# Loop boundary, attention sums, look-ups, last result and the order of one head's scores rearranged

**Profile.** One profiled execution on the slowest core, in us unless ns is written; L12 is line 12 of the kernel. 1 busy time (PEld: TensorE's weight loads), 2 busy tenths in 40 slices (PEclk: granted clock), 3 DMA queues, 4 the chain that ended last, 5 costly groups with the idle time before them and its releaser, 6 DMA issues.

```text
span 873.7 us, 20552 instructions
## 1 busy us (share of the span) xinstructions
PE 829.1 (95%) x6592; PEld 738.1 (84%) x6592; DVE 584.8 (67%) x1670; ACT 519.3 (59%) x1349; POOL 665.4 (76%) x602
## 2 busy tenths in 40 slices
PE   7899999999999999999999999999999989899997
PEld 4777888898879897988888888888898878799997
DVE  8886776767776777676766777676767766733332
ACT  5777665656565756676666656565666555633332
POOL 5999979977897879787978798869977899423323
PEclk9999999999999999999999999999999999999999
DMA  7400010000100010001000100010000000001112
GB/s 243 140 2 2 7 63 2 1 6 13 50 1 5 1 62 1 0 6 62 2 0 6 62 1 0 6 54 8 0 6 13 13 2 1 14 26 29 40 40 61
DMA packets 20987, 22.94 MB, mean 26 GB/s; under 512 B 1888, under 2 KB 18624, under 8 KB 20928
## 3 DMA queue, kind: packets, MB, share of 16 engines
q1 hardware_dynamic: 20928, 22.33, 8.0%
HBM read 15.76 MB, written 2.11 MB: 20 GB/s over the span
## 4 chain that ended last, share of the span: by engine, by line
PE 62%; DVE 18%; issue 9%; ACT 6%; POOL 3%; DVEq 1%; DMA 0%; ACTq 0%; POOLq 0%
PE pj L1028 8%; PE pj L1030 8%; PE pj L1029 8%; PE cb L1203 5%; PE sx L1028 4%; PE sx L1029 4%; PE sx L1030 4%; PE cb L1215 3%; PE tr L1264 3%; DVE att L909 3%; ACT att_mem L622 2%; DVE delta L887 2%; DVE mem L872 2%; PE sx L1086 2%; DVE sig L823 2%
## 5 line engine op out<-in xcount | busy, mean ns | idle before, releaser
L377 POOL TENSOR_SCALAR hit<-idx_now,small 128x544 f32<-128x544 int32 x128 | 275.5, 2153 | 9.4
L383 POOL TENSOR_TENSOR w_acc<-w_acc,hit 128x272 f32<-128x272 f32 x256 | 200.0, 802 | 13.2
L622 ACT ACTIVATE att_mem<-cb,small 64x128 f32<-64x128 f32 x256 | 92.7, 362 | 51.0 <-DVE small L880 44.8
L1028 PE MATMUL pj<-xT_hi,w_hi 128*128 128x512 f32 x254 | 110.9, 437 | 0.1
L887 DVE SCALAR_TENSOR_TENSOR delta<-cb,small,vb 64x128 f32<-64x128 f32 x256 | 89.8, 351 | 25.6 <-ACT att_mem L622 12.2
L1029 PE MATMUL pj<-xT_lo,w_hi 128*128 128x512 f32 x254 | 100.3, 395 | 0.0
L1030 PE MATMUL pj<-xT_hi,w_lo 128*128 128x512 f32 x254 | 100.1, 394 | 0.0
L483 ACT ACTIVATE v<-pj 128x512 f32<-128x512 f32 x64 | 38.0, 596 | 97.3 <-PE pj L1030 96.7
L476 POOL TENSOR_TENSOR hT_lo<-h_f,hT_hi 128x512 fp32r<-128x512 f32 x24 | 32.4, 1356 | 77.3 <-ACT hT_hi L483 77.3
L1215 PE MATMUL cb<-mem,sig 128*128 128x129 f32 x512 | 78.3, 290 | 11.5 <-DVE mem L872 10.8
L1215 PEld LDWEIGHTS cb<-mem,sig 128*128 128x128 f32 x512 | 64.7, 192 | 28.7 <-DVE mem L872 16.0
(11 more groups left out here) (155 smaller groups left out, 2382.2 us busy)
## 6 DMA issues: line engine op xcount, KB each, us to landing
idx_now<-looked SPq DMA_DIRECT2D x8, 272.0 KB, 2.4
looked<-w_acc SPq DMA_DIRECT2D x8, 272.0 KB, 2.4
xn<-in_L_attn_x SPq DMA_DIRECT2D x4, 512.0 KB, 6.3
w_raw<-in_L_attn_Wk SPq DMA_DIRECT2D x8, 256.0 KB, 2.9
w_raw<-in_L_attn_Wq SPq DMA_DIRECT2D x8, 256.0 KB, 3.2
w_raw<-in_L_attn_Wv SPq DMA_DIRECT2D x8, 256.0 KB, 3.6
xn<-in_L_attn_Wo SPq DMA_DIRECT2D x1, 2048.0 KB, 8.3
x_in<-in_L_attn_x SPq DMA_DIRECT2D x16, 128.0 KB, 2.6
```

What stands on the lines that cost most here:

```text
L377: nc.gpsimd.tensor_scalar(hit[:, k % 2, :], idx_now[:, :], float(k), lut_bc[:, k:k + 1], ALU.is_equal, ALU.mult).then_inc(hit_done, 1)
L383: done = nc.gpsimd.tensor_tensor(w_acc[:, cols], w_acc[:, cols], hit[:, k % 2, cols], ALU.add)
L622: nc.scalar.activation(att_mem[to, h, seg - 1, :], cb[h][rows, b * V1:b * V1 + DK], ACT.Copy, scale=r_den[rows, h, b:b + 1])\
L1028: mm(out_, a_hi, b_hi, start=first, stop=False)
```

**Old kernel.**

- median of 3 executions: 878.1 us
- lowest of them: 876.57 us
- the profiled execution: its own time: 875.49 us
- its span in the profile: 873.7 us
- TensorE busy: 829.1 us (95%)
- VectorE busy: 584.8 us (67%)
- ScalarE busy: 519.3 us (59%)
- GpSimd busy: 665.4 us (76%)
- granted TensorE clock: 0.997 of full speed

**Reference program.**

```python
def step(carry, seg):                       # one segment of 64 tokens, per head
    mem, z = carry
    qq, kk, vv = seg
    sigma_q = jax.nn.elu(qq) + 1.0
    scores = jnp.einsum('bhsk,bhtk->bhst', qq, kk) / scale
    scores = jnp.where(causal_mask, scores, -jnp.inf)
    att_dot = jax.nn.softmax(scores, axis=-1) @ vv
    att_mem = sigma_q @ mem / (sigma_q @ z)
    sigma_k = jax.nn.elu(kk) + 1.0
    delta = vv - sigma_k @ mem / (sigma_k @ z)
    mem_new = mem + jnp.einsum('bhsk,bhsv->bhkv', sigma_k, delta)
    z_new = z + sigma_k.sum(axis=-2, keepdims=True).transpose(0, 1, 3, 2)
    att = beta * att_mem + (1.0 - beta) * att_dot
    out = att.reshape(Bsz, SEG, H * DV) @ Wo
    return ((mem_new, z_new), out)
...
gate = xn @ lut[gate_idx].T; up = xn @ lut[up_idx].T      # 688 wide
g = silu((silu(gate) * up) @ lut[down_idx].T)
return x + s * g                                          # s: the attention's output
```

**Patch.** Six things change:

- GpSimd's look-up: the first "hit" of a turn is computed ahead of the clearing of w_acc; the indices of the next turn are loaded once the last "hit" is computed, and no longer after w_acc has been stored; the clearing of w_acc waits for that store (not in the first turn).
- VectorE: a step's end (the low part of the turned attention, the next block's sigma) becomes a function of its own, and the end of the step with t = 0 stands at the head of the loop's body instead of its end.
- VectorE, in all steps: `att_sum(0)`, `applied_last(0)`, `att_sum(1)`, `applied_last(1)` in turn, where before both sums stood ahead of both `applied_last`. `softmax_max` of head 0 stands no longer between the two `applied_last`.
- VectorE, in steps with odd t: the products `pv(1, 0)` are read ahead of `sigma(w, 1 - par, 3)`, and `softmax_max` of head 0 stands ahead of `pv(1, 1)`.
- Steps with odd t (and the first): TensorE computes head 1's scores ahead of the last fill, and with odd t ScalarE takes head 0's exponentials ahead of emptying that fill.
- The last block's second half of the result is computed, activated, multiplied, added and stored in two quarters; the second quarter of it uses the bank tr1.

```diff
--- before.py
+++ after.py
@@ -304,10 +304,10 @@
                 sp.wait_ge(vb_done, n * 2 * NB)
                 sp.wait_ge(beta_done, n)
                 load_beta(n)
+                sp.wait_ge(hit_done, n * LUT)
+                indices_in(n)
                 sp.wait_ge(acc_done, n * (LUT + 1))
                 sp.dma_start(looked_f[:, bass.ds((n - 1) * LW, LW)], w_acc[:, :]).then_inc(looked_out, 16)
-                sp.wait_ge(looked_out, n * 16)
-                indices_in(n)
             sp.wait_ge(acc_done, NHP * (LUT + 1))
             sp.dma_start(looked_f[:, (NHP - 1) * LW:NW], w_acc[:, :]).then_inc(looked_out, 16)
 
@@ -323,18 +323,21 @@
                     for k in range(NP):
                         sp.dma_start(x_in[:, i * NP + k, :], rows(x, t, i, k)).then_inc(x2_loaded, 16)
 
-            def store(t):
-                for i in range(QB):
+            def store(t, last=False):
+                for i in range(1 if last else QB):
                     sp.wait_ge(y_done, t * QB + i + 1)
                     for k in range(NP):
                         sp.dma_start(rows(out, t, i, k), g_out[:, i, k, :]).then_inc(stored, 16)
+                for k in range(NP if last else 0):
+                    sp.wait_ge(y_done, t * QB + 1 + k + 1)
+                    sp.dma_start(rows(out, t, 1, k), g_out[:, 1, k, :]).then_inc(stored, 16)
 
             load_x(0)
             with sp.Fori(0, NB - 1) as t:
                 store(t)
                 sp.wait_ge(stored, 16 * TPB * (t + 1))
                 load_x(t + 1)
-            store(NB - 1)
+            store(NB - 1, last=True)
             sp.wait_ge(stored, 16 * TPB * NB)
 
 
@@ -368,14 +371,18 @@
                 nc.gpsimd.tensor_tensor(w_lo[:, i, :], w_raw[:, i, :], w_hi[:, i, :].bitcast(fp32), ALU.subtract)\
                   .then_inc(w_lo_done, 1)
 
-            def look_up(n, k):
+            def look_up(n, k, first_turn=False):
 
                 if k == 0:
                     pool.wait_ge(idx_now_in, n * 16 + 16)
+                    nc.gpsimd.tensor_tensor(spare[:, 0:1].bitcast(i32), idx_now[:, 0:1], idx_now[:, 0:1], ALU.subtract)
+                nc.gpsimd.tensor_scalar(hit[:, k % 2, :], idx_now[:, :], float(k), lut_bc[:, k:k + 1],
+                                        ALU.is_equal, ALU.mult).then_inc(hit_done, 1)
+                if k == 0:
+                    if not first_turn:
+                        pool.wait_ge(looked_out, n * 16)
                     nc.gpsimd.tensor_tensor(w_acc[:, :].bitcast(i32), idx_now[:, :], idx_now[:, :], ALU.subtract)\
                         .then_inc(acc_done, 1)
-                nc.gpsimd.tensor_scalar(hit[:, k % 2, :], idx_now[:, :], float(k), lut_bc[:, k:k + 1],
-                                        ALU.is_equal, ALU.mult).then_inc(hit_done, 1)
 
                 pool.wait_ge(acc_done, n * (LUT + 1) + k + 1)
                 pool.wait_ge(hit_done, n * LUT + k + 1)
@@ -410,7 +417,7 @@
                 k = 0
                 for t in range(NB):
                     for _ in range((5, 4, 4, 0)[t] if last else 3 if t != NB - 2 else 2):
-                        look_up(hp, k)
+                        look_up(hp, k, first_turn)
                         k += 1
                     pool.wait_ge(acc_done, hp * (LUT + 1) + k + 1)
                     if first_turn and t == 1:
@@ -664,11 +671,14 @@
                         wo_store(hp * NP + t // 2 - 1, hp, t // 2 - 1, sx[0])
                     else:
                         wo_store(hp * NP - 1, hp - 1, NP - 1, sx[0])
+                if front and t % 2:
+                    softmax_exp(u + 1, 0)
                 fill(5)
                 if swap:
                     split_hi(hp + 1, V_)
                 if front:
-                    softmax_exp(u + 1, 0)
+                    if t % 2 == 0:
+                        softmax_exp(u + 1, 0)
                     attT(0)
                     if front2:
                         fill_out(u + 2, 0, False)
...
@@ -916,13 +929,6 @@
                     dve.wait_ge(pv_read, 4 * u + 2 * h + 2)
                     nc.vector.tensor_tensor(att[:, h, 1:3], att[:, h, 1:3], att_mem[:, h], ALU.add).then_inc(att_done, 1)
 
-                def attT_rest(h):
-
-                    dve.wait_ge(attT_hi_out, 2 * u + h + 1)
-                    nc.vector.tensor_tensor(runs(attT_lo[:, :, :], t, h), in_runs(tr[h]),
-                                            runs(attT_hi[:, :, :].bitcast(fp32), t, h), ALU.subtract)\
-                        .then_inc(attT_out, 1)
-
                 def other(fills):
                     if not front:
                         weights_rest(fills)
@@ -935,37 +941,55 @@
                     sigma(w, 1 - par, 1)
                 other((1, 2))
                 applied(1)
-                other((3,))
                 pv(0, 0)
                 mem_add(1)
+                other((3,))
                 if front:
                     sigma(w, 1 - par, 2)
                 other((4,))
                 applied(2)
                 pv(0, 1)
                 mem_add(2)
+                with_wo = t % 2 == 0
+                if not with_wo:
+                    other((5,))
+                    pv(1, 0)
                 if front:
                     sigma(w, 1 - par, 3)
-                other((5,))
-                pv(1, 0)
+                if front and not with_wo:
+                    softmax_max(w, 0)
+                if with_wo:
+                    pv(1, 0)
                 pv(1, 1)
 
                 for h in range(HU):
                     att_sum(h)
-                with_wo = t % 2 == 0
-                for h in range(HU):
                     applied_last(h)
-                    if front and h == (1 if with_wo else 0):
-                        softmax_max(w, 0)
+                if front and with_wo:
+                    softmax_max(w, 0)
                 if front:
                     softmax_max(w, 1)
+            def step_end(hp, t, last=False):
+                u = hp * NB + t
+                par = t % 2
+                front = not (last and t == NB - 1)
+                w = u + 1
+
+                def attT_rest(h):
+
+                    dve.wait_ge(attT_hi_out, 2 * u + h + 1)
+                    nc.vector.tensor_tensor(runs(attT_lo[:, :, :], t, h), in_runs(tr[h]),
+                                            runs(attT_hi[:, :, :].bitcast(fp32), t, h), ALU.subtract)\
+                        .then_inc(attT_out, 1)
+
                 for h in range(HU):
                     attT_rest(h)
                     if h == 0 and not (last and t >= NB - 2):
                         sigma(w + 1, par, 0)
                     if not front:
                         hidden(0, h)
-                other(range(NFT_GU, NFT))
+                if not front:
+                    weights_rest(range(NFT_GU, NFT))
 
             sigma(0, 0, 0, first=True)
             normalise(1)
@@ -990,22 +1014,33 @@
             sigma(1, 1, 0)
             step(0, 0, first=True)
             with dve.Fori(0, NHP - 1) as hp:
+                step_end(hp, 0)
                 for t in range(1, NB):
                     step(hp, t)
+                    step_end(hp, t)
                 step(hp + 1, 0)
+            step_end(NHP - 1, 0, last=True)
             for t in range(1, NB):
                 step(NHP - 1, t, last=True)
+                step_end(NHP - 1, t, last=True)
...
@@ -1140,11 +1175,11 @@
                 pe.wait_ge(ft_out, 1 if j == 0 else NFT_GU - 1)
                 gate_up(0, j, (0,))
 
-            def down(t):
+            def down(t, last=False):
                 pe.wait_ge(ft_out, NFT)
                 pe.wait_ge(g_done, t * 2 + 2)
 
-                for i in range(2):
+                for i in range(1 if last else 2):
                     for j in range(NJ):
                         if i == 0:
                             pe.wait_ge(h_lo_done, t * NJ + j + 3)
@@ -1152,6 +1187,12 @@
                             rows = slice((2 * i + n) * P, (2 * i + n + 1) * P)
                             done = mm3(cb[i][:, n * D:(n + 1) * D], hT_hi[:, j, rows], hT_lo[:, j, rows],
                                        dn_hi[:, j, :], dn_lo[:, j, :], j + n == 0, j + n == NJ)
+                    done.then_inc(down_done, 1)
+                for n in range(2 if last else 0):
+                    rows = slice((2 + n) * P, (3 + n) * P)
+                    for j in range(NJ):
+                        done = mm3((cb[1], tr[1])[n][:, 0:D], hT_hi[:, j, rows], hT_lo[:, j, rows],
+                                   dn_hi[:, j, :], dn_lo[:, j, :], j == 0, j == NJ - 1)
                     done.then_inc(down_done, 1)
 
             def step(hp, t, first=False, last=False):
@@ -1306,10 +1347,8 @@
                 apply(3)
                 if with_wo:
                     score(0)
-                    score(1)
+                score(1)
                 fill(5)
-                if not with_wo:
-                    score(1)
                 if not front:
```

(18 more changed lines are left out.)

**Predicted.** TensorE was taken to bound the kernel, busy 829.1 of 873.7 us, so only its idle time could shrink; terms of 3, 3.5, 3 and 1.3 us made 11 us off about 877, giving 867 us, range 861 to 875.

**Effect.** Change in run time: -1.2%.

The changed kernel takes 866.92 us, the median of its executions (865.9 us at the lowest), against 877.22 us before: a ratio of 0.9884, with an interval of 0.9868 to 0.9900. That is 10 us less. 867 us was forecast. One execution of each kernel took about 1610 us; the two medians include it, and the ratio leaves it out (866.39 against 876.57 us).

A forecast was written before the change was run, and what follows sets the result against it.

The forecast's parts named there:

- look-ups that start sooner: GpSimd's look-ups start some 4.5 us sooner with the store off its path; 3 us gained in the last turn.
- the loop boundary: VectorE's jump falls where it waits for ScalarE anyway; 0.5 us in each of seven turns, 3.5 us.
- the order of sums and scores: Head 0's transposes are freed from the other head's sum; net 0.2 us in 16 steps, 3 us.
- the tail: At the kernel's end both 0.69 us additions, the activation and one of two stores' issues halve; 1.3 us.
- the way to the other side: Scores ahead of the fill only turn one TensorE wait into another, 0.5 us more in each odd step; 880 us.
- the stated danger: Moved scores only exchange TensorE's waits, and GpSimd's added overlap lengthens VectorE's instructions, eating the gains; 880 us.

The follow-up runs named there:

- few look-up columns: The kernel before, with the look-up's two operations on 8 of 544 columns and every wait kept: 886.53 us, ratio 1.0132.
- few look-up columns and the moved boundary: The kernel before, with the look-up's two operations on 8 of 544 columns and VectorE's step end moved to its loop's head: 884.30 us, ratio 1.0105.

**Why the prediction was right in its sum, and where its steps missed.**

The forecast was 867 us out of four terms: 3 us from look-ups that start sooner, 3.5 us from the loop boundary (the end of a step put at the head of VectorE's loop), 3 us from the order of sums and scores, 1.3 us from the tail. Measured were 866.92 us. The sum was met, the mechanism of two of the terms was not: the boundary was worth about 2 us more than its term and the order 1 to 2 us less. That these errors cancelled is luck.

The main cause of the gain is the loop boundary together with the look-ups. VectorE limits the steps with t = 1: it runs almost without a pause from the boundary to the transposes of the attention, so the 0.8 us that it lost at the boundary reached TensorE. Moving the boundary took this wait away: TensorE's wait for the memory fell from 10.8 us to 6.1 us with the move alone, to 3.8 us in the whole. But moved alone it gained nothing in time (ratio 1.0010, interval 0.9995 to 1.0024). VectorE, 0.9 us sooner, met GpSimd's sums of the look-up and its scaled values in its last stretch. An instruction of 0.28 us took 0.85 us there, VectorE's busy time rose from 584.8 to 590.1 us, and the 4.7 us that TensorE no longer waited for the memory came back as 4.8 us of wait for the attention.

With the look-ups changed too, GpSimd's wait at the head of a turn fell from 5.1 us to 0.9 us at most. It had finished its look-ups before VectorE's last stretch and took up the scaled values 1.9 us sooner in the step. The instruction of 0.28 us was still hit (0.82 us), but the two sums of the attention took 0.75 us in place of 1.35 us. Then the wait for the attention didn't rise (14.9 us with the look-ups alone, 13.9 us with look-ups, boundary and tail), and each of these steps fell from 21.65 to 20.91 us, where the boundary alone had brought it from 21.60 to 21.47 us. Leaving the boundary out of the whole change cost 5.4 us (871.12 us, ratio 0.9946 against 0.9884). So the term of 3.5 us was too small, and it was wrongly taken to stand for itself.

The look-ups' own term had the mechanism right. Before, TensorE waited 2.64 us for the first values in the last turn, and this wait went. What the forecast left out is that the granted clock was 0.50 in the 3 us behind this wait. With the look-ups changed alone this step fell by 3.95 us. In all, the steps fell by 3.2 us, as those with t = 0 grew by 0.26 us each. The timed gain was 1.8 us (ratio 0.9980, interval 0.9968 to 0.9993), which is less than the 3 us forecast.

The order of sums and scores is the term that missed. TensorE's wait for the attention did fall, from 13.6 to 6.4 us in the whole, but a new wait of 6.2 us for VectorE's reading stands ahead of head 1's scores. The forecast had named exactly this as the way to the other side and still booked 3 us net. Alone the order made the kernel 2 us slower (ratio 1.0024, interval 1.0013 to 1.0034). Without the order the rest of the change took 867.78 us: 0.9 us lost by the steps and 2 us by the ratios, the latter with intervals that overlap.

The tail was right: 1.3 us forecast, 1.4 us measured alone (ratio 0.9984). One word of it was not: of the two operations of 0.69 us that it calls additions, the first is a multiplication.

The other half of the stated danger, that GpSimd lengthens VectorE's instructions, came true with the boundary alone, a little with the order alone, and not with the look-ups: VectorE's busy time was 584.8 us before, 590.1 us with the boundary alone, 586.7 us with the order alone, 579.8 us with the look-ups alone and 579.4 us after.

The ratios of the four parts alone multiply to 0.9998, and together they give 0.9884. The step lengths explain a part of this gap: 6.0 us from the parts one by one against 8.5 us together. For the steps with t = 1 the timelines and waits with and without each partner show its cause, the phase between the two engines. The rest lies outside these steps or in executions without a trace. With the boundary alone they had a lower granted clock (0.993 in the mean of ten, 0.997 for the whole change), and why stays open. That the look-ups and not the tail are the boundary's partner is argued, from GpSimd's place in the timelines and from the fact that the tail acts only in the last block, behind all of these steps; a kernel with boundary and look-ups alone wasn't tried.

**What to carry to other kernels.**

When the limiting engine is delayed at one place and shares something with another engine at a later one, price the two together: look which of the other engine's instructions will lie under the last stretch once it comes sooner. Parts of a change tried one by one can add up to much less than the whole gain, so leave one out of the whole as well. And a wait that ends on the same engine as the next one is not gained until that engine has less in its way there.

**What the runs showed of the hardware.**

VectorE's instructions with two inputs in SBUF grow when GpSimd's with two inputs run: sigma's 128x128 part takes 0.28 us by itself and 0.73 to 0.85 us in the rows above, under w_acc, v_first or vb. By the Trainium skill, "SBUF — State Buffer", section "Who interferes with whom", a VectorE instruction with two SBUF inputs contends with a GpSimd instruction that reads SBUF. The trace agrees with it for those pairs. It doesn't for these rows of GpSimd's hit, which reads SBUF with one tensor: in the kernel after, the timeline shows a sum with two SBUF inputs at its short 0.41 us in the middle of a hit of 2.10 us, and here the measurement decides. There is one kind of exception: with the order alone such a sum took 0.76 and 0.77 us, 0.2 us behind the recorded start of a hit.

```profile
435.60 2.10 POOL L379 TENSOR_SCALAR hit<-idx_now,small 128x544 f32<-128x544 int32 x1
...
436.62 0.41 DVE L930 TENSOR_TENSOR att<-att,att_mem 128x256 f32<-128x256 f32 x1
```

VectorE's products that read one of their inputs from a PSUM bank (128x128) took 0.34 to 0.35 us each in the kernels before and after, with the boundary alone and with few look-up columns: no GpSimd instruction lengthened them.

TensorE's clock fell to its lower level of 1.2 GHz behind a single pause: 0.50 was granted in the 3 us after the pause of 2.64 us. With few look-up columns and the moved boundary the mean clock of a step was 0.93 in some turns with a wait of 1.6 us and 1.00 in others (windows of two steps with t = 1, columns as above; the clock is the number ahead of the last two):

```profile
428.30:451.40 23.10, 21.26 (x155) 18.03 (x154) 16.44 (x48) 14.36 (x39) 5.58 (x16) 0.93 0.00 0
...
524.30:545.80 21.50, 19.66 (x156) 16.81 (x155) 16.45 (x48) 14.18 (x39) 5.52 (x16) 1.00 0.00 0
```

Such a step took 1.6 us more, twice the wait that one would have counted as saved at the boundary.
